# VectorE's chained steps split into single, interleaved instructions, and the output factors moved behind all gathers in an attention and mixture-of-experts block

### What is the reference?

```python
# L0_attn_x: 2 x 1024 tokens of width 128; 8 experts, top 2, 2 shared experts of width 128
def attn(x, ...):
    Q, K, V = x @ Wq.T + bq, x @ Wk.T + bk, x @ Wv.T + bv
    attn = softmax(causal(Q @ K.T / sqrt(128)))
    return attn @ V

def ffn(x, ...):
    scores = softmax(x @ gate_w.T)
    _, idx = top_k(scores + gate_bias, 2)
    weights = take_along_axis(scores, idx)
    for e in range(8):                       # each token meets its two experts
        gate_e = sum(where(idx == e, weights, 0))
        y += gate_e * ((silu(x @ w1[e].T) * (x @ w3[e].T)) @ w2[e].T)
    z = silu(x @ sw1.T) * (x @ sw3.T) @ sw2.T
    return y + z

x = layernorm(x + attn(x))
x = layernorm(x + ffn(x))
```

### What was edited?

VectorE's helper `link`, which waited for each step right where it was issued, gives way to `made` and `after`: each step counts up a semaphore, and only the step that needs it waits. The router, the slots, the tile table, the rows of the gathers and the second normalisation are taken apart into single steps, with buffers of their own for each chunk or unit, and one written-out order threads them through each other; so are the orders of the other engines. The first expert table and the table of rows have separate semaphores. The rows of chunks 0 and 1 are made in one pass. One of the two shared steps of chunk 0 and its down projection now stand behind group 5, and the shared experts of chunk 1 behind group 13; the h buffer gives the routed steps four places and the shared steps two of their own. For chunks 1 to 3 the shared part is added behind the gathered rows, for chunk 0 ahead of them as before. The factors of the second normalisation are five calls behind the last gather. The core of the diff:

```diff
-    STEPS = ([("s", 0, s) for s in range(SH)] + [("r", n, 0) for n in range(RG0[2])]
-             + [("s", 1, s) for s in range(SH)] + [("r", n, 0) for n in range(RG0[2], NR)]
-             + [("s", f, s) for f in (2, 3) for s in range(SH)])
+    STEPS = [("s", 0, 0), ("r", 0, 0), ("r", 1, 0), ("r", 2, 0), ("r", 3, 0), ("r", 4, 0), ("r", 5, 0),
+             ("s", 0, 1), ("r", 6, 0), ("r", 7, 0), ("r", 8, 0), ("r", 9, 0), ("r", 10, 0), ("r", 11, 0),
+             ("r", 12, 0), ("r", 13, 0), ("s", 1, 0), ("s", 1, 1), ("s", 2, 0), ("s", 2, 1), ("s", 3, 0),
+             ("s", 3, 1)]
...
-    PARTS = [(0, CT), (CT, 2 * CT), (2 * CT, 3 * CT), (3 * CT, NT - 2), (NT - 2, NT - 1), (NT - 1, NT)]
...
+    FACTORS = [(0, 8), (8, 12), (12, 14), (14, 15), (15, 16)]
+    PARTS = [(0, 4), (4, 8), (12, 14), (14, 15), (15, 16), (8, 12)]
+    STATS = [(0, 4), (4, 8), (8, 12), (12, 14), (14, 16)]
...
-            for f in (2, 3):
-                for t in range(CT):
-                    scatter(f, t)
-            for f in (0, 1, 2):
-                for t in range(CT):
-                    gather(f, t)
...
+            gather(3, 2)
+            gather(3, 3)
             rstd2_tiles(0)
             rstd2_tiles(1)
-            for t in range(CT):
-                gather(3, t)
-            for k in range(2, len(PARTS)):
-                rstd2_tiles(k)
+            rstd2_tiles(2)
+            rstd2_tiles(3)
+            rstd2_tiles(4)
...
         def _(dve):
-            steps = [0]
-
-            def link(ins):
-                steps[0] += 1
+
+            done = {}
+
+            def made(ins, step):
+                done[step] = 1 + max(done.values(), default=0)
                 ins.then_inc(dve_step, 1)
-                dve.wait_ge(dve_step, steps[0])
+
+            def after(step):
+                dve.wait_ge(dve_step, done[step])
...
+            def router_esum(f):
+                dve.wait_ge(expo_ready, f + 1)
+                made(nc.vector.tensor_reduce(esum[:, f], expo[:, f], AX.X, ALU.add), ("esum", f))
+
+            def router_einv(f):
+                after(("esum", f))
+                made(nc.vector.reciprocal(einv[:, f], esum[:, f]), ("einv", f))
...
+            def rows_first(u):
+                by_expert, of, tiles = of_unit(u)
+                for f in UNITS[u]:
+                    slot_no_there(f)
+                made(nc.vector.tensor_tensor(row[:, of, :], by_expert, by_tile(row_base[:, u, :], tiles), ALU.add),
+                     ("row", u))
...
-            def shared_sum(f):
+            def shared_sum(f, t0=0, t1=CT, to=False):
+
                 dve.wait_ge(ffn_made, Z["s", f] + 1)
-                nc.vector.tensor_tensor(y2[:, CT * f:CT * (f + 1), :], ps_z[:, :].rearrange("p (t d) -> p t d", d=D),
-                                        x1[:, CT * f:CT * (f + 1), :], ALU.add).then_inc(z_free, 1)
-
-            def routed_sum(f, t0=0, t1=CT):
+                if to:
+                    for t in range(t0, t1):
+                        after(("routed", f, t))
+                g0, g1 = CT * f + t0, CT * f + t1
+                ins = nc.vector.tensor_tensor(y2[:, g0:g1, :], ps_z[:, P * t0:P * t1].rearrange("p (t d) -> p t d", d=D),
+                                              (y2 if to else x1)[:, g0:g1, :], ALU.add)
+                if t1 == CT and ("s", f) != Z_USES[-1]:
+                    ins.then_inc(z_free, 1)
+                else:
+                    made(ins, ("shared", f, t1))
+                for t in range(t0, t1):
+                    shared_by[f, t] = t1
...
+            norm1_sum(15)
+            norm1_var(14)
+            norm1_stats(15)
+            norm1_mean(15)
+            norm1_var(15)
+            norm1_apply(12)
+            table_tiles(1)
+            norm1_apply(13)
+            norm1_apply(14)
+            norm1_apply(15)
+            pick_w(2)
+            rows_rank(0)
+            rows_skipped(0)
+            table_upto(1)
+            table_end(1)
+            rows_rank(1)
+            router_lmax(3)
+            router_cent(3)
             h_step(0)
-            norm1_apply(NT - 1)
+            rows_first(0)
+            rows_add(0)
+            slots_sum(2)
+            gates_gated(2)
+            router_esum(3)
+            router_einv(3)
+            skip_tiles(1)
+            table_step(1)
             h_step(1)
-            router_centre(3)
-            pick_w(0)
+            router_score(3)
+            router_biased(3)
+            pick_w(3)
+            h_step(2)
...
+            routed_first(2)
+            routed_second(2)
+            shared_sum(2, to=True)
             h_step(20)
-            shared_sum(2)
+            norm2_stats(2, last="shared")
             h_step(21)
+            norm2_mean(2)
+            routed_first(3, 0, 2)
+            norm2_mean(1)
+            routed_second(3, 0, 2)
+            routed_first(3, 2, 3)
+            routed_second(3, 2, 3)
+            norm2_var(1)
+            norm2_var(2)
+            shared_sum(3, 0, 3, to=True)
+            norm2_stats(3, last="shared")
+            routed_first(3, 3, 4)
+            norm2_mean(3)
+            routed_second(3, 3, 4)
+            shared_sum(3, 3, 4, to=True)
+            norm2_var(3)
+            norm2_stats(4, last="shared")
             norm2_apply(0)
+            norm2_mean(4)
             norm2_apply(1)
-            routed_sum(2)
-            norm2_stats(2)
-            shared_sum(3)
-            routed_sum(3, 0, 2)
-            norm2_stats(3, 0, 2)
-            routed_sum(3, 2, 3)
-            norm2_stats(3, 2, 3)
-            routed_sum(3, 3, 4)
-            norm2_stats(3, 3, 4)
+            norm2_var(4)
+            norm2_apply(2)
             norm2_apply(3)
             norm2_apply(4)
...
+            attend(15)
             ranks(2)
-            attend(NT - 1)
-            for j in range(len(STEPS)):
-                kind, n, s = STEPS[j]
-                if j == 2:
-                    transpose_x1(3)
-                    logits(3)
-                    transpose_x_in(0)
-                    transpose_x_in(1)
-                    down(1)
-                if kind == "r" and 0 < n and n + 1 < NR:
-                    transpose_x_in(n + 1)
-                up(j)
-                if j > 2:
-                    down(j - 1)
-                if j == 2:
-                    ranks(3)
-            down(len(STEPS) - 1)
+            up(0)
+            transpose_x1(3)
+            transpose_x_in(0)
+            logits(3)
+            transpose_x_in(1)
+            up(1)
+            up(2)
+            transpose_x_in(2)
+            transpose_x_in(3)
+            down(1)
+            up(3)
+            down(2)
+            up(4)
+            ranks(3)
+            transpose_x_in(4)
+            transpose_x_in(5)
+            down(3)
+            up(5)
+            down(4)
+            up(6)
+            down(5)
+            transpose_x_in(6)
+            transpose_x_in(7)
+            down(6)
+            up(7)
+            up(8)
+            down(0)
+            transpose_x_in(8)
+            up(9)
+            transpose_x_in(9)
+            down(8)
...
+            down(14)
+            up(17)
+            down(15)
+            up(18)
+            down(16)
+            up(19)
+            up(20)
+            down(18)
+            up(21)
+            down(20)
```

More of the change, by code:

```diff
@@ L35, in attention_moe_block @@
     UNIT_OF = [u for u, chunks in enumerate(UNITS) for _ in chunks]
+    LAST_OF = [chunks[-1] for chunks in UNITS]
     MORE = [(TOPK * C * len(chunks) - 1) // P for chunks in UNITS]
@@ L44, in attention_moe_block @@
     RING = 7
+    HR = 4
     WRING = 4
@@ L394, in _ @@
+            scatter(3, 1)
+            scatter(3, 2)
+            scatter(3, 3)
+            gather(0, 0)
+            gather(0, 1)
+            gather(0, 2)
+            gather(0, 3)
+            gather(1, 0)
+            gather(1, 1)
+            gather(1, 2)
+            gather(1, 3)
+            gather(2, 0)
+            gather(2, 1)
+            gather(2, 2)
+            gather(2, 3)
+            gather(3, 0)
+            gather(3, 1)
+            gather(3, 2)
+            gather(3, 3)
             rstd2_tiles(0)
@@ L549, in _ @@
-            centred(2)
-            scaled(2)
+            kq_first(2, ps_z[:, :])
+            exp(1)
+            kq_later(0, 3)
+            pT_out(1, 0)
+            exp(2)
+            exp(3)
+            pT_out(2, 0)
+            exp(4)
+            kq_later(1, 0)
+            kq_later(1, 1)
+            pT_out(3, 0)
+            pT_out(4, 1)
+            exp(5)
+            exp(6)
+            pT_out(5, 0)
+            pT_out(5, 1)
+            v_later(1, 0)
+            exp(7)
+            pT_out(6, 1)
@@ new lines, in _ @@
+            x1T_out(0)
+            exp(8)
+            router_exp(0)
+            pT_out(7, 1)
+            kq_later(1, 2)
+            exp(9)
+            pT_out(8, 0)
+            exp(10)
+            kq_later(1, 3)
+            v_later(1, 1)
+            pT_out(9, 0)
```

(197 more changed lines are left out.)

942 lines of the change are left out of this document (573 added, 369 removed).

### What did one profiled run look like?

The page is one execution under the profiler, slowest core; times in us unless marked ns, Lnnn a source line. Parts: engine busy times, 40 slices in busy tenths (PEclk is TensorE's granted clock), DMA queues, the critical chain, the costliest instruction groups (busy, mean ns, idle before and its releaser), DMA issues.

```text
span 160.8 us, 2908 instructions
## 1 busy us (share of the span) xinstructions
PE 128.9 (80%) x888; PEld 102.9 (64%) x888; DVE 108.5 (67%) x433; ACT 66.1 (41%) x136; POOL 82.5 (51%) x113
## 2 busy tenths in 40 slices
PE   6899998988669599598897999999999997950000
PEld 2367667757448377596497999999689962640000
DVE  5057675456948988885469678566666699398660
ACT  3256446351143346516583455556443552103020
POOL 4005322041136487774877772006777777887840
PEclk9999999999999999969999999999999999999555
DMA  4999999992000101112753743763671473143112
GB/s 102 282 325 304 405 422 422 424 422 95 0 4 35 35 33 53 42 42 64 213 150 116 230 131 112 214 201 115 186 192 49 117 195 104 49 107 105 49 49 82
DMA packets 24559, 25.23 MB, mean 157 GB/s; under 512 B 2272, under 2 KB 21600, under 8 KB 23520
## 3 DMA queue, kind: packets, MB, share of 16 engines
q1 hardware_dynamic: 15056, 17.11, 31.6%
q0 software_dynamic: 2048, 4.20, 8.9%
q10 hardware_dynamic: 7440, 3.75, 8.2%
HBM read 9.91 MB, written 15.14 MB: 156 GB/s over the span
## 4 chain that ended last, share of the span: by engine, by line
PE 49%; POOL 17%; DVE 14%; issue 8%; DMA 4%; ACT 3%; DVEq 1%; POOLq 1%
POOL y_back L356 14%; PE ps_s L1043 9%; PE ps_z L968 9%; PE ps_s L931 6%; PE ps_z L1066 5%; PE ps_s L1036 3%; PE ps_m L902 3%; PE ps_t L946 3%; DMA watt<-in_w_att_dram 3%; POOL rstd L327 3%; PE ps_t L1013 2%; PE ps_m L906 2%; PE ps_m L982 2%; DVE negmax L563 1%; DVE xs L596 1%
## 5 line engine op out<-in xcount | busy, mean ns | idle before, releaser
L356 POOL DMA_INDIRECT y_back<-ys_scratch,rows_y x32 | 30.6, 956 | 21.4 <-DMA ys_scratch<-y_out 12.0
L345 POOL DMA_INDIRECT xs_scratch<-x,slots x32 | 31.7, 990 | 9.3 <-issue 8.6
L321 POOL TENSOR_TENSOR rstd<-ve,minus_half 128x1 f32<-128x1 f32 x16 | 9.3, 579 | 39.8 <-DVE ve L609 39.7
L968 PE MATMUL ps_z<-v,pT 128*128 128x128 f32 x144 | 19.8, 284 | 3.6 <-ACT pT L435 3.6
L426 ACT ACTIVATE probs<-ps_s,negmax 128x128 f32<-128x128 f32 (+7 forms) x16 | 11.8, 740 | 26.2 <-DVE negmax L563 26.2
L968 PEld LDWEIGHTS ps_z<-v,pT 128*128 128x128 f32 x144 | 18.0, 194 | 6.6 <-ACT pT L435 4.7
L716 DVE TENSOR_TENSOR h<-silu,ps_s 128x512 f32<-128x512 f32 (+1 forms) x22 | 14.6, 666 | 8.6 <-ACT silu L462 3.9
L931 PE MATMUL ps_s<-kT,qT 128*128 128x512 f32 (+3 forms) x48 | 18.3, 493 | 0.0
L563 DVE TENSOR_REDUCE negmax<-ps_s 128x1 f32<-128x128 f32 (+7 forms) x16 | 12.1, 756 | 8.6 <-PE ps_s L933 8.4
L462 ACT ACTIVATE silu<-ps_s 128x512 f32<-128x512 f32 (+1 forms) x22 | 12.9, 585 | 11.8 <-PE ps_s L1036 9.9
L1036 PE MATMUL ps_s<-x1T,ws 128*128 128x512 f32 x32 | 14.7, 593 | 0.0
(11 more groups left out here) (134 smaller groups left out, 227.9 us busy)
## 6 DMA issues: line engine op xcount, KB each, us to landing
xs_scratch<-y_back SPq DMA_DIRECT2D x2, 4160.0 KB, 19.9
ys_scratch<-y_out ACTq DMA_DIRECT2D x11, 256.0 KB, 2.5
x_in<-xs_scratch SPq DMA_DIRECT2D x29, 64.0 KB, 2.1
x_in<-xs_scratch SPq DMA_DIRECT2D x6, 256.0 KB, 3.2
out_dram<-xs SPq DMA_DIRECT2D x3, 256.0 KB, 2.6
ys_scratch<-y_out ACTq DMA_DIRECT2D x3, 192.0 KB, 3.2
xT<-in_xT_dram SPq DMA_DIRECT2D x2, 256.0 KB, 4.7
xT<-in_xT_dram SPq DMA_DIRECT2D x1, 512.0 KB, 9.5
```

Source lines behind the costliest of these rows:

```text
L321: nc.gpsimd.tensor_tensor(rstd1[:, g:g + 1], ve1[:, g:g + 1], minus_half[:, 0:1], ALU.pow).then_inc(rstd1_ready, 1)
L345: nc.gpsimd.indirect_dma_start(xs_dram[f // 2], bass.IndirectOffsetOnAxis(slots[:, f, k, t:t + 1], 0), x1[:, CT * f + t, :], None).then_in ...
L356: nc.gpsimd.indirect_dma_start(y_back[:, f, t, k, :], None, ys_dram[u], bass.IndirectOffsetOnAxis(rows_y[:, f, k, t:t + 1], 0)).then_inc(g ...
L968: last = mm(ps_z[:, P * t:P * (t + 1)], pT[:, g % 2, P * j:P * (j + 1)], v[:, ST * b + j, :], start=j == 0, stop=j == i)
```

### How long did it take before?

| what | value |
|---|---|
| median of three runs | 164.91 us (161.41 to 166.15) |
| the profiled execution, its own time | 162.5 us |
| its span in the trace | 160.8 us |
| busy: TensorE / VectorE / ScalarE / GpSimd | 128.9 / 108.5 / 66.1 / 82.5 us |
| 0 to 49 us: TensorE / VectorE / GpSimd busy | 42.2 / 28.3 / 12.4 us |
| 49 to 75 us | 21.9 / 21.2 / 18.2 us |
| 75 to 88 us | 11.5 / 8.8 / 9.0 us |
| 88 to 118 us | 30.0 / 21.4 / 13.9 us |
| 118 to 155 us | 23.3 / 28.3 / 28.7 us |
| chain that ended last, by engine | TensorE 49%, GpSimd 17%, VectorE 14% |

### What happened to the run time?

The changed kernel takes 151.1 us (median of four runs, 149.57 to 151.94 us) against 163.68 us (161.41 to 166.15 us): the ratio is 0.93, with a 95% interval of 0.9152 to 0.9448. The profiled execution took 150.96 us, and its span is 149.2 us against 160.8 us, 11.6 us less. Executions of one kernel lie up to 3% apart; with those left out that are over 1.5% above their kernel's fastest, the medians are 150.96 us and 161.93 us, 11.0 us apart. The forecast, 159.8 us with a range from 155.5 us, had the direction and less than half of the size.

The account below looks back on a forecast made before the run. The bound was a chain: TensorE finishes routed groups 0 to 5, GpSimd issues 32 gathers, VectorE finishes the last tile. Terms -4.9 - 2.0 - 2.0 + 3.8 = -5.1 us gave 159.8 us, between 155.5 and 164.5 us in 8 of 10 cases.

Parts of the forecast that it names:

- the term for attention: In attention, threading VectorE's chains, where TensorE idles 4 of the 26 us from 49 to 75 us, may give 2 us.
- The start of the gathers after attention: Between attention and GpSimd's first gather: less work on TensorE ahead of it, so the gathers start 4.9 us earlier.
- one shared step and the down projection: On TensorE, chunk 0's shared work moved behind routed group 5 takes 1.8 + 1.95 = 3.75 us from before the gathers.
- the ranks of the last chunk: Between routed groups 0 and 1: these ranks no longer stand there, taken as 1.1 us off the gathers' start.
- The pow calls out of the gathers: On GpSimd, two pow calls leave the chain of 32 gathers: 2.0 us less.
- The tail: After the last landing: eight tiles normalised, joint statistics, shared part added last, five factors in a row; 3.8 us more.
- The way to no gain: Late shared projections or VectorE's small instructions delaying h products leave gathers hardly earlier, the longer tail paid in full: 166 us.

### Why the size of the prediction was wrong

**Main cause.** The kernel became 12.6 us faster mainly because TensorE stopped waiting for VectorE and ScalarE in attention: its waits there fell from 9.0 us to 2.2 us, and attention ended at 67.62 us in place of 74.77 us. What did that are the new orders of all engines up to the end of attention, taken together. With only those put back the kernel took 160.99 us against 151.1 us with them: 9.9 of the 12.6 us. The waits came back with it, 8.1 us of them, and attention ended at 73.06 us.

**The step that failed** is the term for attention. The prediction gave the threading of VectorE's chains there 2 us, out of the 4 us that TensorE idles between 49 and 75 us, and called it the least sure. It measured 7.15 us between the traces, and these 5.2 us too few are most of the 6.5 us by which the forecast of 5.1 us fell short of the spans' 11.6 us. The true gain in attention is larger still: in the changed kernel's profiled execution the first four projections took 3.78 us in place of 1.98 us, while two versions with the same work and the same orders up to that point had them at 1.98 us and ended attention at 65.82 us, 9.0 us ahead of the kernel before.

Two things were missing from the term. First, the waits ahead of 49 us. The table before has 6.8 us of TensorE's idle time from 0 to 49 us; 2.0 us of it stand ahead of the first projections, and 4.8 us are waits in attention for the same small pieces (of 1.28 and 1.22 us at 44 and 47 us, for a slot number and a normalised tile). The changed kernel has 0.4 us of them. In the part that the prediction looked at, the waits fell from 4.1 to 1.8 us: 2.3 us, close to its 2 us. Second, the clock. In the kernel before, TensorE was idle for 1.76 us up to 68.26 us, and its granted clock then fell to 0.50 (1.2 GHz) from 70.2 to 72.2 us. From 68.26 us on, 14 products and eight transposes took 2.24 and 1.91 us, against 1.73 and 1.07 us in the changed kernel, whose clock stayed at 1.00 from 9.5 to 75 us: 1.35 us. The Trainium skill, TensorE: Matmul & The Clock Gate, Part 1, describes that the clock is gated by how busy the array has been, and the trace before agrees. The fall is no sure part of the old orders, though: with attention's orders put back that wait was 1.15 us, and the clock stayed at 1.00. Together the two make up 8.0 of the 9.0 us; the rest is not assigned.

**Whose order.** The prediction spoke of VectorE's threading alone. With VectorE's whole blocks put back under the other engines' new orders the kernel took 173.39 us (170.12 us at the lowest), slower than before the change; with VectorE threaded under the others' old orders it took 158.09 us, 2.9 us less than with every order old. Neither half carries the gain: the first lost more than all of it (VectorE waited 4.45 us there for a factor behind GpSimd's scatters, and TensorE's granted clock was 0.84 from 62 to 83 us), and the second, whose threading is not that of the changed kernel, brought 2.9 of 9.9 us. TensorE's program asks for results later, and VectorE's makes them sooner.

**The waits at the reader.** With each chained step waited for at once, and the orders as changed, the kernel took 153.97 us, 2.9 us more by the medians; the two lower of its four executions are 1.7 us above the changed kernel's 150.96 us. The prediction had no term for this. With doubled waits it was 157.16 us, so superfluous waits on VectorE's own semaphore are not free either: 97 of them cost about 3 us.

**The start of the gathers after attention**, forecast 4.9 us earlier: right in size, but not shown to be so for its own reasons. The forecast took 3.75 us from one shared step and the down projection that move behind group 5, and 1.1 us from the ranks of the last chunk, which no longer stand between groups 0 and 1. The stretch from attention's end to the first gather fell by 5.6 us between the traces (34.6 to 29.1 us), and by 4.4 us against another trace of the same orders (30.3 us). Putting the two back in front made the kernel 3.2 us slower (154.27 us) and the stretch 32.8 us, 2.5 or 3.7 us longer as one takes the other trace. TensorE's wait of 0.82 us for the ranks is gone in the trace after, but no run tested that alone. The prediction also left out that this stretch hangs on attention's orders: with those old it was 31.7 us. There is little left to win here: in the changed kernel GpSimd's scatters end only 1.67 us ahead of the first gather.

**The pow calls out of the gathers**, forecast 2.0 us less for the two calls that stood among them: right, the gathers' stretch fell by 1.9 us. **The tail**, forecast 3.8 us longer because eight tiles, joint statistics and all factors now come behind the last gather: the mechanism was right, and it measured 3.0 us; VectorE normalises eight tiles (1.10 and 1.08 us) ahead of the last variance. These two belong to one move, and with the factors put back ahead of the last gathers the kernel took 151.5 us against 151.1 us: no difference that can be told.

**The way to no gain**, in which shared work at the end or VectorE's small steps would hold up the products, did not occur: the last gather ended at 136.78 us and the last ten shared products on TensorE, started at 133.85 us, took 1.38 us.

### What carries over to other kernels?

Where one engine's program has whole chains of small steps between results that others wait for, add up the busiest engine's waits over the whole stage, from the view of waits, and not the idle time of one part of it: 9.0 us stood there, and 6.8 us of them went. Change the orders of all the engines that wait for each other together, and test them together; here the old order of one engine under the new orders of the others was worse than all old (173.39 against 160.99 us). Put a wait at the instruction that reads, once, and take a second wait for the same step out.

### What did the runs show of the hardware?

- In these traces small VectorE instructions of up to 32 columns start 0.07 to 0.11 us apart where nothing is waited for between them, and 0.18 to 0.23 us apart with a wait for the one before. The Trainium skill, VectorE: DVE Perf Modes, "The DRAIN you can't avoid", reports that eight copies took the same time with a semaphore after each as with one at the end. For these short instructions the traces differ from that, and the measurement decides.
- A second wait on a semaphore that was already high cost VectorE 0.07 us between two dependent steps (0.28 in place of 0.21 us).
- The same four first projections took 1.98 us in some executions and 3.78 us in others, the changed kernel's profiled one among them, with a granted clock recorded as 1.00 in both. What slowed them is open. One of these products took 1.06 us in place of 0.59 us, a ratio of 1.8. Eight transposes took 1.91 us at a granted clock of 0.50 in the kernel before and 1.07 us at 1.00 in the changed one, the same ratio; that points to the lower clock, but the record doesn't show it. The 1.8 us don't go into the span whole: in a trace with fast projections attention ended 1.8 us earlier, but the first gather started at 96.08 us against 96.69 us, as TensorE then waited 1.76 us for a loaded tile.
